# A selective-scan kernel: the gate one scan later, C ahead of the projections, and the low and x evictions moved

**Trace summary.** The page is one execution under the profiler, slowest core; times in us unless marked ns, Lnnn a source line. Parts: engine busy times, 40 slices in busy tenths (PEclk is TensorE's granted clock), DMA queues, the critical chain, the costliest instruction groups (busy, mean ns, idle before and its releaser), DMA issues. The chain is left out here.

```text
span 12383.9 us, 147114 instructions
## 1 busy us (share of the span) xinstructions
PE 11364.8 (92%) x31734; PEld 5714.7 (46%) x31734; DVE 11090.1 (90%) x11556; ACT 8440.0 (68%) x16133; POOL 9696.4 (78%) x3157
## 2 busy tenths in 40 slices
PE   7999999999999999989999999999999999976899
PEld 3444444444444444444444444444444444444577
DVE  5999999999999999989999999999999999964433
ACT  6777777777777777767777777777777777731232
POOL 5888989999888889988888889898888889830000
PEclk9999999999999999999999999999999999987899
DMA  2111111111111111111111111111111111110000
GB/s 59 47 47 45 49 53 51 47 51 54 45 48 45 55 50 50 48 50 49 48 45 47 53 51 49 50 55 47 47 46 47 55 51 51 48 34 0 4 8 10
DMA packets 427594, 553.53 MB, mean 45 GB/s; under 512 B 87456, under 2 KB 407888, under 8 KB 426720
## 3 DMA queue, kind: packets, MB, share of 16 engines
q1 hardware_dynamic: 426720, 544.23, 14.7%
HBM read 493.68 MB, written 50.38 MB: 44 GB/s over the span
## 5 line engine op out<-in xcount | busy, mean ns | idle before, releaser
L569 POOL TENSOR_TENSOR dbx<-du,b_wide 128x1536 f32<-128x1536 f32 x2048 | 7043.9, 3452 | 840.0 <-DVE hs L1038 838.2
L1038 DVE TENSOR_TENSOR_SCAN hs<-a_bank,dbx 128x384 f32<-128x384 f32 (+1 forms) x7936 | 6967.6, 938 | 271.3 <-ACT a_bank L925 248.2
L925 ACT ACTIVATE a_bank<-delta,decay 128x384 f32<-128x384 f32 x7936 | 4487.7, 582 | 2326.8 <-DVE hs L1038 2288.3
L611 PE MATMUL y_bank<-hc,ident 128*128 128x512 f32 x12288 | 5629.9, 594 | 14.3 <-DVE hc L984 14.3
L984 DVE TENSOR_TENSOR hc<-hs,c_bank 128x1536 f32<-128x1536 f32 x1920 | 3324.1, 1731 | 113.3 <-PE c_bank L601 113.0
L611 PEld LDWEIGHTS y_bank<-hc,ident 128*128 128x128 f32 x12288 | 2293.9, 191 | 2337.8 <-issue 2264.0
L631 PE MATMUL prep_bank<-X,w_in 128*128 128x384 f32 x4144 | 1485.0, 491 | 29.4 <-DMA w_low<-in_L_conv_x_proj 14.7
L667 PE MATMUL prep_bank<-xin,tap_diag 128*128 128x384 f32 x3120 | 1130.5, 498 | 208.5 <-ACT prep_bank L816 190.8
L631 PEld LDWEIGHTS prep_bank<-X,w_in 128*128 128x128 f32 x4144 | 771.3, 191 | 755.9 <-issue 239.8
L667 PEld LDWEIGHTS prep_bank<-xin,tap_diag 128*128 128x128 f32 x3120 | 560.5, 189 | 869.1 <-ACT prep_bank L816 309.7
L525 POOL TENSOR_TENSOR tmp<-tmp,du 128x1536 f32<-128x1536 f32 x258 | 891.6, 3456 | 8.6 <-ACT du L852 6.9
(11 more groups left out here) (166 smaller groups left out, 10176.5 us busy)
## 6 DMA issues: line engine op xcount, KB each, us to landing
b_wide<-bc_scratch SPq DMA_DIRECT2D x2052, 192.0 KB, 2.9
c_wide<-bc_scratch SPq DMA_DIRECT2D x128, 192.0 KB, 3.6
fwd_scratch<-fo SPq DMA_DIRECT2D x64, 384.0 KB, 2.5
fwd_in<-fwd_scratch SPq DMA_DIRECT2D x64, 384.0 KB, 3.4
res_scratch<-fo SPq DMA_DIRECT2D x32, 384.0 KB, 2.9
res_in<-res_scratch SPq DMA_DIRECT2D x32, 384.0 KB, 4.1
w_in<-in_L_conv_in_proj SPq DMA_DIRECT2D x9, 1024.0 KB, 5.5
bc_scratch<-low SPq DMA_DIRECT2D x129, 48.0 KB, 2.6
```

The lines of the kernel that those rows point to most:

```text
L569: nc.gpsimd.tensor_tensor(dbx_buffer(cur, s)[:, :, 1:], du[:, cur.half], wide(b_wide[:, s % SLOTS, :]), ALU.mult).then_inc(dbx_ready.sem, 1)
L611: last = nc.tensor.matmul(y_bank[:, c:c + 512], ident[:, :], flat[:, c:c + 512], start=False, stop=(s == DS - 1), skip_group_check=True)
L925: return nc.scalar.activation(decay_bank(n)[:, 1:1 + HALF], delta[:, ch.half, c, :], ACT.Exp, scale=decay[:, ch.back, c, s:s + 1])
L1038: nc.vector.tensor_tensor_scan(hs[:, s % 2, c, first:], decay_bank(n)[:, first:1 + HALF], dbx_buffer(cur, s)[:, c, first:], 0.0, ALU.mult, ...
```

**Starting point.**

| what | value |
|---|---|
| time, median of 3 runs | 12389.95 us (12389.69 to 12390.61) |
| the profiled execution: time, span | 12385.74 us, 12383.9 us |
| busy in the span: PE, DVE | 11364.8 us (92%), 11090.1 us (90%) |
| busy in the span: POOL, ACT | 9696.4 us (78%), 8440.0 us (68%) |
| scans on DVE (L1038), from `a_bank` | 7936, 6967.6 us, mean 938 ns |
| products with C on DVE (L984) | 1920, 3324.1 us, mean 1731 ns |
| 400 to 10500 us: ACT's copy of x (L789) waited for PE | 348.2 us in 120 waits |
| 400 to 10500 us: PE's skip matmuls (L622) waited for the gate | 264.7 us in 118 waits |
| PE busy, 3000 to 4000 us | 937.60 us |
| DVE busy, 3000 to 4000 us | 981.59 us |

**Reference program.**

```python
def _selective_scan(xc, delta, Bm, Cm, A, Dpar):
    def step(h, t):
        d_t, B_t, C_t, x_t = t
        dA = jnp.exp(d_t[..., None] * A)
        h = dA * h + (d_t * x_t)[..., None] * B_t[:, None, :]
        y = jnp.einsum('bds,bs->bd', h, C_t)
        return (h, y)
    ...
    return jnp.swapaxes(ys, 0, 1) + xc * Dpar

def _mamba_dir(x, ip, cw, cb, xp, dw, db, alog, dpar, op):
    xz = x @ ip
    xin, z = jnp.split(xz, 2, axis=-1)
    conv = lax.conv_general_dilated(...)           # 4 taps, each channel by itself
    xc = jax.nn.silu(jnp.swapaxes(conv, 1, 2) + cb)
    dbl = xc @ xp
    dt, Bm, Cm = (dbl[..., :DTR], dbl[..., DTR:DTR + DS], dbl[..., DTR + DS:])
    delta = jax.nn.softplus(dt @ dw + db)
    A = -jnp.exp(alog)
    y = _selective_scan(xc, delta, Bm, Cm, A, dpar)
    return y * jax.nn.silu(z) @ op
```

**Change tried.** In state 1 the gate and the product behind it follow the second scan instead of the first. The first block of x is projected on PE in state 1, ahead of the skip matmuls, and no longer in state 2 behind C. In states 2 to 9 PE widens C ahead of that state's projections, and not behind them. On ACT in state 3 the two copies of `low` follow the second decay of the state, and the copy of x the fourth; both stood behind the first.

```diff
--- before.py
+++ after.py
@@ -37,8 +37,8 @@
 PE_STEP = {3: (0, 1), 4: (2, 3)}
 PE_OUT = {5: 0, 6: 1}
 PE_VAR = 9
-PE_X_BEHIND_C = 2
-PE_X = {PE_X_BEHIND_C: (0,), 7: (1,), 8: (2,), 9: (3,)}
+PE_C_FIRST = range(2, 10)
+PE_X = {1: (0,), 7: (1,), 8: (2,), 9: (3,)}
 PE_CONV = {10: 0, 11: 1, 12: 2, 13: 3}
 PE_Z = {14: (0, 1), 15: (2, 3)}
 
@@ -48,7 +48,8 @@
 ACT_U, ACT_W, ACT_LN, ACT_V = 6, 7, 8, 9
 ACT_OUT = {6: 0, 7: 1}
 ACT_SQUARE, ACT_RSTD, ACT_AFFINE = 8, 10, 13
-ACT_X = {3: (0,), 9: (1, 2), 10: (3,)}
+ACT_X_LATE = 3
+ACT_X = {ACT_X_LATE: (0,), 9: (1, 2), 10: (3,)}
 ACT_SEED = {10: 0, 11: 1, 12: 2, 13: 3}
 ACT_CONV = {11: 0, 12: 1, 13: 2, 14: 3}
 ACT_HALO = 14
@@ -727,8 +728,7 @@
                     close(s, prv)
                 if nxt is not None:
                     prepare(s, nxt, prv)
-                if s != PE_X_BEHIND_C or cur is None:
-                    convolve(s, nn, nxt, prv)
+                convolve(s, nn, nxt, prv)
                 if s == PE_VAR and prv is not None:
                     close(s, prv)
                 if nxt is not None:
@@ -742,12 +742,13 @@
 
             def round_(cur, nxt, nn, prv):
                 for s in range(DS):
+                    if s in PE_C_FIRST:
+                        widen_c(cur, s)
                     beside(s, cur, nxt, nn, prv)
                     if s == PE_SKIP:
                         begin_y(cur)
-                    widen_c(cur, s)
-                    if s == PE_X_BEHIND_C:
-                        convolve(s, nn, nxt, prv)
+                    if s not in PE_C_FIRST:
+                        widen_c(cur, s)
                     if s > 0:
                         add_state(cur, s - 1)
                     elif prv is not None:
@@ -823,15 +824,17 @@
                 to = sz[:, ch.half, m, :]
                 nc.scalar.copy(by_time(to) if ch.blk == 1 else to, projected(ch, ZP[m])).then_inc(z_read.sem, 1)
 
+            def keep_low(ch):
+                g, half = ch.g, ch.half
+                act.wait_ge(low_made.sem, low_made.at(g, 1))
+                act.wait_ge(split_step.sem, split_step.at(g, 0))
+                act.wait_ge(b_stored.sem, b_stored.at(g, 0))
+                nc.scalar.copy(low[:, :], LOWB[0:NLOW]).then_inc(low_kept.sem, 1)
+                act.wait_ge(c_ready.sem, c_ready.at(g - 1, 0))
+                nc.scalar.copy(bc_parts[:, half, :], LOWB[0:NLOW]).then_inc(split_step.sem, 1)
+
             def prepare(s, ch):
                 g, half, back = ch.g, ch.half, ch.back
-                if s == ACT_LOW:
-                    act.wait_ge(low_made.sem, low_made.at(g, 1))
-                    act.wait_ge(split_step.sem, split_step.at(g, 0))
-                    act.wait_ge(b_stored.sem, b_stored.at(g, 0))
-                    nc.scalar.copy(low[:, :], LOWB[0:NLOW]).then_inc(low_kept.sem, 1)
-                    act.wait_ge(c_ready.sem, c_ready.at(g - 1, 0))
-                    nc.scalar.copy(bc_parts[:, half, :], LOWB[0:NLOW]).then_inc(split_step.sem, 1)
                 for n in range(2):
                     if s == ACT_CAST[n]:
                         act.wait_ge(split_step.sem, split_step.at(g, (2, 4)[n]))
@@ -915,6 +918,8 @@
                         silu(c0, None)
                     take_x(s, c1)
                     seed(s, c1, None)
+                    if s == ACT_LOW:
+                        keep_low(c0)
                     prepare(s, c0)
                     if s == DS - 1:
                         for m in range(MC):
@@ -949,7 +954,8 @@
                                 make_decay(nxt)
                             if s == ACT_SILU:
                                 silu(nxt, cur)
-                            take_x(s, nn)
+                            if s != ACT_X_LATE:
+                                take_x(s, nn)
                             if prv is not None:
                                 close(s, prv)
                             seed(s, nn, prv)
@@ -957,6 +963,10 @@
                             if s == DS - 1:
                                 for m in (0, 1):
                                     read_z(nxt, m)
+                        if c == 1 and s == ACT_LOW:
+                            keep_low(nxt)
+                        if c == 3 and s == ACT_X_LATE:
+                            take_x(s, nn)
                         if c == (3 if s == ACT_SILU else 2):
                             if s > 0:
                                 save_carry(cur, s - 1)
@@ -1038,7 +1048,7 @@
                         nc.vector.tensor_tensor_scan(hs[:, s % 2, c, first:], decay_bank(n)[:, first:1 + HALF],
                                                      dbx_buffer(cur, s)[:, c, first:], 0.0,
                                                      ALU.mult, ALU.add).then_inc(scan_done.sem, 1)
-                        if c == 0:
+                        if c == (1 if s == DVE_GATE else 0):
                             if s == DVE_GATE and prv is not None:
                                 gate_y(prv)
                             if s > 0:
```

**Estimate beforehand.** VectorE was taken to bound the 128 rounds, waiting 2.1 us a round for decays and C; less 0.3 us, 1.8 us a round 128 times gives 230 us, to 12160 us, range 12090 to 12280.

**Outcome.** The edit saved 1.1% of the run time.

| what | before | after |
|---|---|---|
| time, median | 12389.82 us (4 runs, 12387.98 to 12390.61) | 12258.39 us (4 runs, 12253.67 to 12259.24) |
| ratio | 1 | 0.9893, 95% interval 0.9876 to 0.9910 |
| the profiled run: span | 12383.9 us | 12256.1 us |
| mean granted clock of TensorE (PE) | 0.975 | 0.985 |
| stretches with a granted clock of 0.50 in the trace's clock records, lying in 400 to 10400 us of the span | 74, together 273 us | 7, together 44 us |

The kernel is 131 us faster. The rounds show how: before, each direction had two lengths, 1.7 us apart. After, each has one. In the forward direction it is not even the shorter of the two: 82.5 us against 82.3.

A forecast was written before the change was run, and what follows sets the result against it.

The forecast's parts named there:

- The clock stays up and the C wait goes: State 1's gate gap, split by the x projection: C then comes before low, ending C waits of 103.9 us over 120 rounds.
- The old decay wait of state 3 goes: State 3: low about 0.6 us earlier where the clock had fallen, next decay just in time; the wait cost VectorE 1.12 us.
- 0.3 us a round for the later x copy and step activations: Allowance for these later steps, taken off the 2.1 us of waits a round, leaving a gain of 1.8 us.
- almost a whole state: States 4 to 9: projections now wait for VectorE's product, but were said to have almost 5.06 us of slack.
- The forecast's own fallback: If the clock still falls, the wait moves to the next decay (1.3 us); about 1.0 us a round gained, 12260 us.

**Why the prediction was right in direction and too large in size.**

It forecast 12160 us, with a range of 12090 to 12280; measured were 12258.39 us.

**The main cause of the measured gain is TensorE's clock.** While VectorE gates y, TensorE had 2.23 us without work. In one such round the granted clock behind this gap was 0.61 to 0.65 of full speed in the two windows of the earlier trace rows, since a stretch of 3.41 us at 0.50 lay across them and the rest had 1.00. The 12 skip matmuls then took 4.51 us instead of 2.84. C for state 2 stood behind them, and VectorE waited 1.53 us for it, in 74 of the 128 rounds. Of the 74 stretches at half clock 68 begin at the skip matmuls, from 0.5 us before their start to 1.4 us after it, and 67 of these rounds have the C wait. With work in the gap the granted clock behind it was 1.00. The number that shows it: the kernel before with 10 repeated C matmuls put into that gap, and nothing moved, took 12259.97 us against 12380.65 us beside it (121 us, a ratio of 0.9902; the whole change has 0.9893). Its stretches at half clock between 400 and 10400 us went from 74 to 6, and its C waits from 103.9 us to none. Over skip matmuls behind the gap the windows show 0.50 where x was back in state 2 and the gap was empty, and 1.00 where the gap had work in it.

**"The clock stays up and the C wait goes": right.** 74 stretches became 7, 103.9 us of C waits became 0.5 us. Over the whole program, and not only between 400 and 10500 us, there were 74 C waits of about 1.53 us: 113 us of the 131.

**"The old decay wait of state 3 goes": right, but others took its place.** That wait was 1.1 us in each round, and it did vanish. Low came in time, as forecast. It was 132 of the 148.6 us of decay waits between 400 and 10500 us and not all of them: 14 us lay in state 8 of the backward rounds, behind ScalarE's square, and the change left them there.

**"0.3 us a round for the later x copy and step activations": this is the step that failed.** The waits for decays in the changed kernel are 125.9 us in about 120 rounds, against 148.6 us before; 0.3 us a round would be 36 us. The 90 us beyond that, and 9 us more of waits for GpSimd's products (23.5 against 14.2), make up about the 98 us by which the forecast was too low. The parts were each left out or sized too small:

- 0.44 us in both directions behind the step activations. TensorE's step projections wait 0.43 us for the late x copy, ScalarE starts on them late, and its next decay is late. With only ScalarE's copies of x and low put back behind the first decay of state 3, this wait went and one of 0.43 us came a state earlier; the time stayed, 12257.86 us.
- 0.32 and 0.22 us (forward, the two output copies) and 0.38 us (backward, the variance). The prediction granted the projections behind C "almost a whole state" of slack. That is VectorE's slack for C. ScalarE reads those projections in its own order, between decays, and had no such slack. C ahead of the projections is shown to be the cause: put alone into the kernel before, it brought all three waits, and with C ahead in state 2 only they nearly went. But C of state 3 then came 0.61 us late (83.7 us of C waits), and the time was 12252.66 us, the same within the interval.

The waits of VectorE, added up from its timeline by their place in the round (400 to 10500 us, in whole microseconds), put a price on each part. "Behind low and the steps" are the waits of states 3 and 4; "behind C ahead" are those behind states 5, 6 and 9:

| kernel | for C | for decays behind low and the steps | for decays behind C ahead |
|---|---|---|---|
| before | 104 | 132 | 0 |
| before, gap filled | 0 | 131 | 0 |
| before, C ahead of the projections alone | 0 | 260 | 55 |
| changed | 1 | 50 | 58 |
| changed, the copies of x and low put back | 0 | 53 | 59 |
| changed, C ahead in state 2 only | 84 | 1 | 6 |
| changed, x back in state 2, gap filled | 0 | 138 | 57 |

So with the clock up, x ahead of the skip matmuls takes the waits behind low and the steps from 138 us to 50, a gain of 88 us, and C ahead of the projections costs 58 us. The later copies show no gain of their own (50 against 53 us); the later gate was not taken by itself. C ahead in states 3 to 9 is not simply a loss in the changed kernel, since without it C itself comes late. No run moved x alone, so whether it keeps its gain without the other parts is not shown.

**The parts of the change, taken by themselves.** C ahead of the projections, put alone into the kernel before, made it 91 us slower (12471.88 against 12380.65 us). The C wait of 1.53 us was swapped for 1.65 us more of decay wait (2.76 instead of 1.1), since x and low end no earlier. On top came 55 us of waits behind C ahead and more rounds at half clock (84 stretches for 74). The change without its x move was 177 us slower than the kernel before beside it (12560.69 against 12383.22 us): the gap was 3.08 us, and the half clock came in 109 stretches. The same with the gap filled by repeated matmuls took 12351.17 us. So the x projection in the gap does two things, worth together about 300 us there: 210 us by the clock, and 93 to 99 us because low and the steps no longer wait for it. The other parts cost most of what the second gives: with the gap filled, the kernel before was 121 us faster than without, and the one with the later gate, C ahead and the later copies only 32 us faster.

**The forecast's own fallback**, 12260 us if the clock still fell, met the measured time for a wrong reason: the clock did not fall behind the gate, and the decay waits took the difference. That it fits is luck.

**What to carry to other kernels.**

Where an engine waits a few microseconds for another once a round, look at the granted clock just behind the gap and not only at the gap: useless matmuls in it are a quick test of what the clock costs, and here they gave 121 us where a reordering in five parts gave 131. When an order is changed so that a wait goes, follow it to the next instruction of every in-order engine that reads what was moved: with C alone widened ahead, a wait of 1.53 us went and the next one grew by 1.65. Give slack to each reader, not to the work: a projection early enough for VectorE was late for ScalarE.

**What the runs showed of the hardware.**

In the kernel before, a gap of 2.23 us on TensorE (2.47 in a few rounds) stood ahead of the skip matmuls in 126 of the 128 rounds. In most rounds 2.92 us of work lay ahead of it, and ahead of that a shorter gap, 0.21 to 0.24 us in the backward rounds and 1.33 to 1.36 us in the forward ones. The skip matmuls took over 4 us in 75 rounds, and in 74 of these a C wait of 1.3 to 1.6 us followed: in 56 of 64 backward rounds, but in only 18 of 64 forward ones. In each of the four forward stages there are stretches at half clock that begin four rounds, 331.1 us, apart (in the first at 400.0, 731.1, 1062.2 and 1393.3 us of the span). With C ahead of the projections alone and the same gap of 2.23 us, the skip matmuls took over 4 us in 43 of 64 forward rounds.

So it is not the gap's length alone; what decides in which round the clock falls stays open. With a gap of 3.08 us there were 109 stretches at half clock, and still the skip matmuls took 2.84 us or less in 13 of 64 forward rounds. With gaps of about 1.34 us (the changed kernel), 0.61 us (before, gap filled) and 1.45 us (x back, gap filled) they did so in every round but two of the changed kernel, the first rounds of two stages, with 3.99 and 4.12 us. But a shorter gap was no proof against a fall: with C ahead in state 2 only, 17 stretches came behind the step projections, where TensorE had idled for 0.61 us. A fall in the kernel before cost the skip matmuls 1.67 us in most cases, and the round 1.7 us.
